# Rank computation of the next turn moved between the four records of a turn, and a clear moved from VectorE to GpSimd

**Profile.** How to read it: one execution, slowest core, us unless ns; L and a number is a source line. 1 busy time by engine, 2 the same in 40 slices (tenths; PEclk the granted TensorE clock), 3 DMA queues, 4 the chain that set the end, 5 groups by cost and what they waited for, 6 DMA issues and landing times.

```text
span 4905.0 us, 140191 instructions
## 1 busy us (share of the span) xinstructions
PE 3750.3 (76%) x36172; PEld 2916.0 (59%) x36173; DVE 3289.4 (67%) x9314; ACT 1244.3 (25%) x2644; POOL 2973.1 (61%) x3107
## 2 busy tenths in 40 slices
PE   6132332677777797788888888888888889999988
PEld 4021111455555444577777755777777567777776
DVE  9444444466666554488888845888888458888874
ACT  0011110344444312222222222222222222222223
POOL 3355555777777312677777714777776147777751
PEclk7566666778788898999999999999999999999999
DMA  9322222678875213566666034666651346666412
GB/s 372 104 76 71 77 71 74 123 144 143 139 144 95 56 61 98 163 166 175 171 167 160 12 94 133 165 177 167 169 144 14 102 138 171 177 169 172 119 31 69
DMA packets 625196, 621.88 MB, mean 127 GB/s; under 512 B 430255, under 2 KB 490079, under 8 KB 620353
## 3 DMA queue, kind: packets, MB, share of 16 engines
q0 software_dynamic: 196448, 443.25, 33.0%
q1 hardware_dynamic: 417408, 167.04, 15.6%
q10 hardware_dynamic: 11232, 10.23, 0.6%
HBM read 671.77 MB, written 123.01 MB: 162 GB/s over the span
## 4 chain that ended last, share of the span: by engine, by line
PE 43%; issue 12%; DVE 7%; DMA 7%; ACT 6%; POOL 4%; DVEq 1%; ACTq 1%; POOLq 0%; SPq 0%
PE bank L1752 14%; PE bank L1766 6%; ACT side L979 5%; PE bank L1748 5%; POOL ring L720 4%; DMA ring<-dst_rows,work 4%; PE bank L1734 4%; DVE work L1315 3%; PE bank L1671 3%; PE bank L1802 3%; DMA work<-edge_records 2%; PE bank L1681 2%; PE bank L1647 1%; PE bank L1806 1%; DVE bank L1323 1%
## 5 line engine op out<-in xcount | busy, mean ns | idle before, releaser
L783 POOL DMA_INDIRECT ring<-kv_rows,work x1776 | 1772.3, 998 | 595.7 <-issue 436.7
L1752 PE MATMUL bank<-big,side 128*128 x7104 | 1058.9, 282 | 0.0
L1752 PEld LDWEIGHTS bank<-big,side 128*128 128x128 f32 x7104 | 936.1, 192 | 48.8
L720 POOL DMA_INDIRECT ring<-dst_rows,work x592 | 591.0, 998 | 190.9 <-issue 161.9
L1748 PE MATMUL bank<-neg,work 128*128 128x256 bf16 x1776 | 484.3, 273 | 214.9 <-ACT side L979 207.9
L1315 DVE TENSOR_REDUCE work<-bank 128x32 f32<-128x512 f32 x888 | 578.4, 681 | 56.2 <-PE bank L1752 50.7
L1368 DVE TENSOR_TENSOR work<-bank,work 128x1024 f32<-128x1024 f32 x444 | 543.5, 1224 | 15.3
L1734 PE MATMUL bank<-ident,ring 128*128 128x128 f32 x3552 | 513.5, 282 | 52.6 <-DMA ring<-kv_rows,work 37.5
L1339 DVE TENSOR_TENSOR work<-work,bank 128x64 f32 x1776 | 392.1, 221 | 222.2 <-DVE work L1339 101.6
L968 ACT ACTIVATE work<-work 128x64 f32<-128x64 f32 x444 | 114.0, 257 | 1671.8 <-DVE work L1326 1668.1
L1766 PE MATMUL bank<-work,ring 128*64 128x64 f32 x14208 | 513.5, 225 | 28.2 <-DVE work L1368 15.4
(11 more groups left out here) (244 smaller groups left out, 4770.7 us busy)
## 6 DMA issues: line engine op xcount, KB each, us to landing
edge_records<-ring POOLq DMA_DIRECT2D x37, 1024.0 KB, 41.1
work<-edge_records SPq DMA_DIRECT2D x148, 256.0 KB
ring<-kv_rows,work POOLq DMA_INDIRECT x1776
kv_rows<-side SPq DMA_DIRECT2D x75, 256.0 KB, 2.0
work<-edge_packs SPq DMA_DIRECT2D x444, 40.0 KB
hiddenT<-ring POOLq DMA_DIRECT2D x75, 128.0 KB, 2.0
ring<-dst_rows,work POOLq DMA_INDIRECT x592
big<-big SPq DMA_DIRECT2D x36, 256.0 KB, 3.2
```

The costliest lines, as they stand in the source:

```text
L720: pool.indirect_dma_start(qg[t], None, qrows, bass.IndirectOffsetOnAxis(ap=rec[g][:, k, R_DST:R_DST + 1].bitcast(I32), axis=0), bounds_che ...
L783: pool.indirect_dma_start(kv[t], None, kvrows, bass.IndirectOffsetOnAxis(ap=index[g][:, k:k + 1].bitcast(I32), axis=0), bounds_check=live_ ...
L1752: m = mm(banks[2 + z][:, cs + 8 * WIN * j:cs + 8 * WIN * (j + 1)], kT[k][:, P * j:P * (j + 1)], q, start=False, stop=j == 1)
```

**Old kernel.**

| what | value |
|---|---|
| median of 3 runs | 4908.54 us (4906.96 to 4912.9) |
| profiled execution, its own time | 4906.67 us |
| its span in the profile | 4905.0 us |
| TensorE busy over the span | 3750.3 us, 76% |
| VectorE busy over the span | 3289.4 us, 67% |
| GpSimd busy over the span | 2973.1 us, 61% |
| GpSimd's indirect scatters of the first stage (line 699) | 392, about 1 us each |
| GpSimd idle before those of one of the two record buffers, waiting for VectorE's record (line 1141) | 288.4 us in 14 waits |

**Task.**

```python
h = jnp.maximum(_layernorm(x, axis=-1), 0.0)
# first layer, edges row -> col
edge_in = jnp.concatenate([h[row], h[col], edge_attr], axis=-1)
msg = jax.nn.relu(edge_in @ W1.T + b1) @ W2.T + b2
agg = jax.ops.segment_sum(msg, row, num_segments=h.shape[0])
# ... gated update of x, then three attention layers over the same edges, each ending in a segment_sum
```

**Change tried.** VectorE's turn is split into parts. After the first record of turn m the one-hots of turn m + 1 are built, and ranks of turn m + 1 stand behind the second record (columns 0 and 1), the third (2 to 4) and the fourth (5 and 6). In turn 0 the first two records are written, then the statistics of x are taken, then the other two follow with the ranks of turn 1. The clear goes from VectorE, before turn 1, to GpSimd, behind the last scatter. The programs of TensorE, ScalarE and SyncE are as they were.

```diff
             with pool.Fori(1, TURNS) as m:
                 scatter(m)
+            steps(pool.memset(bigf[96:128, 0:BLOCKS * HID], 0.0))
             for s in range(2):
                 pool.wait_ge(pr_scat[s], 16 * CH * (CHUNKS // 2))
             barrier(pool, B_PREP)
...
-            def turn_of_edges(m):
+            def next_hots(m):
                 for s in range(STREAMS):
                     v.wait_ge(pr["hot_free"], m * STREAMS + (s + 1 - STREAMS + TURNS * STREAMS))
                     hold(v)
                     one_hots(m, s)
-                for i in range(CH):
+
+            def ranks(m, first, last):
+                for i in range(first, last):
                     for s in range(STREAMS):
                         n = STREAMS * i + s
                         v.wait_ge(pr["rank_psum"], m * (CH * STREAMS) + (n + 1))
...
+            def ranked(m):
                 v.wait_ge(pr["pos"], m * (CH * STREAMS) + CH * STREAMS)
                 hold(v)
-                for s in range(STREAMS):
-                    record(m, s)
-            turn_of_edges(0)
+            next_hots(0)
+            ranks(0, 0, CH)
+            ranked(0)
+            record(0, 0)
+            record(0, 1)
...
             stats_v(step, stats0, pr["var"], pr["root"], 1)
             v.sem_inc(pr["norm"], 1)
-            step(v.memset(bigf[96:128, 0:BLOCKS * HID], 0.0))
-
-            with v.Fori(1, TURNS) as m:
-                turn_of_edges(m)
+            record(0, 2)
+            next_hots(1)
+            ranks(1, 0, 2)
+            record(0, 3)
+            ranks(1, 2, CH)
+            ranked(1)
+
+            with v.Fori(1, TURNS - 1) as m:
+                record(m, 0)
+                next_hots(m + 1)
+                record(m, 1)
+                ranks(m + 1, 0, 2)
+                record(m, 2)
+                ranks(m + 1, 2, 5)
+                record(m, 3)
+                ranks(m + 1, 5, CH)
+                ranked(m + 1)
+            for s in range(STREAMS):
+                record(TURNS - 1, s)
             v.wait_ge(pr["hot_free"], 2 * TURNS * STREAMS)
```

**Effect.** New time over old: 0.9967, so close to no change.

The changed kernel takes 4894.34 us (median of 6 runs, 4888.74 to 4895.88) against 4910.37 us (median of 6, 4900.83 to 4917.86): a ratio of 0.9967, 95% interval 0.9954 to 0.9980. That is 16 us, where 27 were forecast. The profiled execution took 4895.03 us.

The account below looks back on a forecast made before the run. GpSimd's scatters were taken to bound the first stage, with x moving the wait to mid-turn; -20 (turns) - 12 (start of turn 1) + 5 (clear) = -27, or 4882 us, range 4855 to 4903.

Parts of the forecast that it names:

- The wait for x: First stage, mid-turn: third record stands behind ranks needing x, loaded after the second scatter lands; third scatter starts 11 us late.
- the case that x does not hold the record: First stage, third record of a turn: if x does not delay it, the time falls to about 4731 us.
- the length of a turn: First stage, 12 turns: about 49.4 us a turn instead of 51.1, 12 times 1.7, or 20 us saved.
- The wait to be removed: GpSimd at a turn's start: 14.2 us idle until VectorE has ranked the next turn and written its first record.
- The fourth record: First stage, behind the second node block: may cost GpSimd another 1 us a turn.
- The start of turn 1: TensorE's ranks, released by the w_attr load after the statistics: start at 198.7 comes about 12 us earlier.
- The clear: On GpSimd behind the last scatter: 6656 elements a partition take 6.2 us and add about 5.
- The way to the other side: First stage: both node blocks hold back their records, 4 us more a turn; with the clear, near 4930 us.

**Why the prediction was right, and which term was mis-sized.**

The change was forecast to gain 27 us and to end at 4882 us; it gained 16 and ends at 4894.34, inside the range of 4855 to 4903. The main cause of so small a gain is the load of x: with the ranks spread between the records, GpSimd could have saved nearly all of its waiting at the start of a turn, 13.8 us on the mean of 12 turns, but 11.4 us of it came back ahead of the third scatter, whose record now waits for that load.

- **The wait for x was forecast and is shown.** The prediction said that the second column of ranks stands behind a node block whose x is loaded only when the second scatter of the turn has landed, and that GpSimd's third scatter of a turn would therefore start 11 us late. It starts 11.4 us late (541.26, after a last issue that ended at 529.88; 11.4 is also the mean of 12 turns), and the chain of waits from GpSimd through VectorE, TensorE and ScalarE ends at the x load issued at 532.11. With that load issued before the third and fourth attribute loads, the same VectorE program took 4730.72 us, 164 us less, and GpSimd waited for a record for 0.3 us in all between 222 and 700 us. The figure given for the case that x does not hold the record, 4731 us, is what this kernel took. That it fits to the microsecond is partly luck: it counts on 177 us less in the first stage, the first gather came 171 us earlier than in the kernel before, and the rest lies in later stages, for no reason that is shown. In the old order the same early load changed nothing (4907.14 us, a ratio of 0.9997), so the load by itself was no cost before.
- **The mis-sized term is the length of a turn.** Forecast were 49.4 us, 1.7 less than before, or 20 us over 12 turns. Measured are 50.2 us after 51.2, 1.0 less, and the stretch from the first scatter of turn 1 to the end of the last is 638.55 us instead of 649.77: 11.2 us. Means over 12 turns show three terms that were too kind. The wait to be removed was put at 14.2 us, read from two successive turns; its mean is 13.8. The fourth record, "another 1", is waited for 1.5 us (1.2 to 2.6). And the 28 issues of a turn, whose length the forecast left as it was, take 29.05 us in sum instead of 28.63, the longer ones beside the one-hots. Together that is 1.3 us a turn; GpSimd's other idle time, 8.19 us after 8.75, gives 0.6 back.
- **The start of turn 1 was right.** Forecast 12 us, measured 12.0: TensorE's ranks begin at 185.78 instead of 198.67 and the first scatter of turn 1 at 208.42 instead of 220.41. The statistics of x now end near 138.4, and SyncE issues w_attr at 146.43 instead of 159.26, right behind the fourth attribute load (145.96). Of the 12.0 us, 0.7 are no work of the change: the first scatter of turn 0, ahead of it, is at 126.90 in the one profile and 127.62 in the other. The start keeps its gain without the rest of the split: with the old order in turns 2 to 13, turn 1 began at 209.65, and with the clear on GpSimd paid for, the first gather of the second stage still came 8.0 us earlier than in the kernel before.
- **The clear was right.** Forecast 5 us behind the last scatter, from 6.2 us of work; it takes 5.68 us and costs 4.45 (14.1 us from the last scatter to the first gather, 9.65 with the clear on VectorE, where it fits into TensorE's wait for w_attr).
- **The sum by the trace** is 12.0 + 11.2 - 4.45 = 18.8 us, which is the 18.75 us by which the first gather comes earlier. The medians show 16; the rest of the program, which the change does not touch, differed by up to 17 us among the profiles of six kernels.
- **The way to the other side** (both node blocks hold back their records by 4 us more a turn) did not come: the fourth record added 1.5 us of waiting a turn, with some 1 forecast.

The Trainium skill, page "DMA: Bandwidth & Descriptors", section "Rules for kernel authors", advises to issue a DMA early and to wait on it late, so that its fixed cost overlaps. As to the early issue the traces agree with it for the changed order alone: it was worth 164 us there and nothing in the old order, because there the wait already lay under other work.

**What to carry to other kernels.**

When work is moved ahead to fill a wait, follow each of its inputs back to the DMA that brings it, and see behind which waits that DMA stands in its own queue's program; a load placed for the old order can return the whole wait at another point. The sign is a total of waiting that hardly falls (13.8 and 12.9 us a turn here) while its number of pieces grows. A change of order on one engine is then finished by a change of order on the queue that feeds it, and either half alone can measure as almost nothing (16 us and none here, 177 us together).

**What the runs showed that was not expected.**

While VectorE builds the four one-hots of a turn (about 1.6 us each, both operands in SBUF), GpSimd's issues of the indirect scatter take 1.28 us and follow each other every 1.58 us, instead of 0.97 and 1.28. In the changed kernel's timeline, VectorE's four one-hots, and below them GpSimd's issues:

```profile
508.57 6.43 DVE L1077 TENSOR_TENSOR work<-work 128x1456 bf16<-128x1456 bf16 x4 [0.57 <-DVE work L1139]
```

```profile
507.96 0.97 POOL L699 DMA_INDIRECT edge_records<-ring,work  x1 [0.30 <-issue]
509.24 1.85 POOL L699 DMA_INDIRECT edge_records<-ring,work  x1 [0.30 <-issue]
511.39 1.28 POOL L699 DMA_INDIRECT edge_records<-side,work  x1 [0.30 <-issue]
512.98 1.28 POOL L699 DMA_INDIRECT edge_records<-side,work  x1 [0.30 <-issue]
514.56 1.28 POOL L699 DMA_INDIRECT edge_records<-side,work  x1 [0.30 <-issue]
516.15 0.97 POOL L699 DMA_INDIRECT edge_records<-side,work  x1 [0.30 <-issue]
```

One issue ends per one-hot, so each may be waiting for VectorE's instruction to end; that was not tested by itself. The Trainium skill, page "SBUF — State Buffer", section "Who interferes with whom", states that a VectorE instruction with two SBUF inputs contends with a GpSimd instruction that reads SBUF; the pace of 1.58 us in this trace fits it, but no run here shows that this is the cause. The 28 issues of a turn take 1.5 us more than 28 times 0.97 before the change, and 1.9 us more after it, as means over 12 turns.
